# The first head pair's values: copied on chip by GpSimd instead of read back from a scratch in DRAM

## The chip, the cores and the metric

The kernel runs on one core of a Trainium2 chip. The metric is the device time of one execution in microseconds (us). Engines are named as the profile names them: PE is TensorE's matmul, PEld its weight load, DVE is VectorE, ACT is ScalarE, POOL is GpSimd, SP is SyncE, which here only waits on semaphores and issues DMAs.

## The reference, cut to what matters

A cross attention of 16 heads of 64 over 2048 queries and 1601 context rows plus one "null" key and value, followed by a feed-forward net with weights of plus and minus one. All is float32.

```
q = layer_norm(x, g_norm) @ Wq                      # 2048 x 1024
k, v = split(context @ Wkv)                         # 1601 x 1024 each, context is 1601 x 192
k = concat([null_kv[0], k]);  v = concat([null_kv[1], v])     # per head: 1602 keys
attn = softmax((q * s) @ (k * s).T)                 # s*s = 64 ** -0.5
out = layer_norm((attn @ v) @ Wout, g_out)
x = x + out;   x = x + ffn(layernorm(x))            # three layers: 512->1024->1024->256
```

The change touches only how `v` of the first two heads gets to the place from which `attn @ v` reads it.

## The kernel before, in words

**Tiling.** The 16 heads are worked through as 8 pairs of two heads, 128 columns of the values each. The 1602 keys are 13 tiles of 128 (`KT`); in the last tile (`NULL_TILE`, 12) rows 0 to 64 are context, row 65 (`NULL_ROW`) is the null key, and the rest is padding. The 2048 queries are 4 blocks of 512. A pair has 4 x 13 = 52 steps (one key tile by one query block), which go two by two through 26 cycles.

**The head.** Before the first pair, a list `HEAD` written out by hand sets the order on every engine. Among its jobs are 26 `V` jobs, two for each key tile: PE computes 128 keys by 512 value columns (`project_v`, lines 1445 to 1450), ACT copies the half from PSUM to a tile `vsb` (`evac_v`, line 873; two `vsb` buffers, one for even and one for odd key tiles), and when both halves are there, SP stores all 1024 columns to the DRAM scratch `v_scratch` (`store_v`, line 570). There the values are sorted by pair. The last tile is stored by two DMAs: its 65 rows of context (line 570) and its 62 rows of padding (line 573); row 65 of the scratch is filled early from the input `null_kv` (line 621). Between the `V` jobs PE also does the maxima over the scores of the first pair's first query blocks (line 1463), which DVE reduces (line 1167).

**Values of a pair.** A pair reads its values from a tile `vp` of 128 x 13 x 128 float32 (832 KB), one buffer for even and one for odd pairs. At the end of the head SP waits until every store has landed (`v_stored`, and `v_rest` for the 62 rows, line 635) and issues one DMA that loads `vp[0]` from the scratch (line 637). Then it enters the loop over the pairs, where the weights of the next pair (lines 531 to 533) and `vp[1]` (line 654) are loaded in the same way.

**The first cycles of a pair.** In a cycle PE does, in this order: one job of maxima ahead (line 1463), the scores of two steps (line 1597, three matmuls for each head, added onto a seed that ACT and DVE have written, lines 973 and 1289), another job of maxima, the values of the two steps of the cycle before (`values`, line 1610), and now and then a projection for the next pair (lines 1512 to 1514). ACT turns the scores into probabilities (line 993), POOL adds them up over the key tiles (`add`, line 761). In cycle 1 PE waits for `v_loaded[0]` before its first values (line 1662). The instructions of an engine run in the order in which they are written: what stands behind that wait on PE waits with it.

Of the kernel before, what the change touches and what calls it, by code (L numbers as in the profile page):

```python
# [22 lines left out]
P = 128  # L23
SEQ, DIM = 2048, 256
CTX, CDIM = 1601, 192
HEADS, HD = 16, 64
# [6 lines left out]
KT = (KEYS + P - 1) // P  # L33
KPAD = KT * P
NULL_TILE, NULL_ROW = CTX // P, CTX % P
# [215 lines left out]
def xattn_ffn_kernel(nc, x, ctx_in, mask, g_norm, null_kv, wq, wkv, wout, g_out, k0, k1, k2, s0, s1, s2, out):  # L251
    v_dram = nc.dram_tensor("v_scratch", [PAIRS, P, KT, P], F32, kind="Internal").ap()
# [5 lines left out]
    with ExitStack() as es:  # L258
# [3 lines left out]
        def sem(name):  # L262
            return es.enter_context(nc.semaphore(name))
# [5 lines left out]
        def sb(name, shape, dt=F32, region=""):  # L269
            size = 1  # L270
            for n in shape[1:]:
                size *= n
            size = (size * (1 if dt == U8 else 4) + 63) // 64 * 64
            t = nc.alloc_sbuf_tensor_at(name, shape, dt, offset=at[region])
            at[region] += size
            return t
# [47 lines left out]
        vp = [sb("vp0", [P, KT, P]), vp1]  # L324
# [7 lines left out]
        vsb = [sb(f"vsb{r}", [P, INNER], region="head") for r in range(2)]  # L332
# [83 lines left out]
        ld_wv, ld_null_k = sem("ld_wv"), sem("ld_null_k")  # L416
        init = sem("init")
        v_hi, v_lo, v_null, v_rest = sem("v_hi"), sem("v_lo"), sem("v_null"), sem("v_rest")
        ld_gn, gT_made, gcol_made = sem("ld_gn"), sem("gT_made"), sem("gcol_made")
        ident_made = sem("ident_made")  # L420
        clear_ctx = sem("clear_ctx")
# [5 lines left out]
        vh_made, vh_free = sem("vh_made"), sem("vh_free")  # L427
# [5 lines left out]
        v_loaded = [sem(f"v_loaded{u}") for u in range(2)]  # L433
# [79 lines left out]
        def pair_loop(eng, body):  # L513

            body(FIRST_PAIR, PLAN_FIRST, True, False)
            for n in range(1, PAIRS - 1):
                body((n, n // 2, n % 2), PLAN, False, False)
            body(LAST_PAIR, PLAN_LAST, False, True)
# [18 lines left out]
        def _(sp):  # L537
# [29 lines left out]
            def store_v(kt):  # L567
                sp.wait_ge(vh_free, 2 * (kt + 1))
                keys = slice(0, NULL_ROW if kt == NULL_TILE else P)
                sp.dma_start(v_dram[:, keys, kt, :].rearrange("r p d -> p r d"),  # L570
                             vsb[kt % 2][keys, :].rearrange("p (r d) -> p r d", d=P)).then_inc(v_stored[kt % 2], 16)
                if kt == NULL_TILE:
                    sp.dma_start(v_dram[:, NULL_ROW + 1:P, kt, :].rearrange("r p d -> p r d"),
                                 vsb[kt % 2][NULL_ROW + 1:P, :].rearrange("p (r d) -> p r d", d=P)).then_inc(v_rest, 16)

            def store_shift(n, qb):
                b = blocks(n, qb)
                sp.wait_ge(row_made, b + 1)
                sp.dma_start(m_dram[n, qb].rearrange("g (t w) -> (g t) w", w=P), rowbuf[qb % 2][:, :]).then_inc(shift_stored, 16)

            def spread_shift(n, qb):
                b = blocks(n, qb)
                sp.wait_ge(shift_stored, 16 * (b + 1))
                if b >= 2:
                    by_vector, by_scalar = seeds_until(KT * (b - 1) - 1)
                    sp.wait_ge(seeded_v, by_vector)
                    sp.wait_ge(seeded_a, by_scalar)
                sp.dma_start(shift[qb % 2][:, :, :], m_dram[n, qb].unsqueeze(0).broadcast_to([P, 2, QW])).then_inc(shift_set[qb], 16)
# [35 lines left out]
            for _, job in HEAD:  # L624
                if job[0] == "V" and job[1] % 2 and job[2]:
                    store_v(job[1] // 2)
                    stores += 1
                    if stores == 1:
                        spread_shift(0, 0)
                elif job[0] == "MX":  # L630
                    store_shift(0, 0)
                    stores = 0
            for r in range(2):
                sp.wait_ge(v_stored[r], 16 * ((KT + 1 - r) // 2))
            sp.wait_ge(v_rest, 16)
            sp.wait_ge(v_null, 32)
            sp.dma_start(vp[0][:, :, :], v_dram[0]).then_inc(v_loaded[0], 16)

            def load_ot(b):
                sp.dma_start(otb[:, :, :], o_dram[:, :, bass.ds(b * QW, QW)].rearrange("k p q -> p k q")).then_inc(ot_loaded, 16)  # L640
# [77 lines left out]
        def _(gp):  # L718
# [78 lines left out]
                            normalise_o(n, qb - 1)  # L797
            gp.sem_inc(sums_p, 1)
            gp.wait_ge(init, 6)
            pair_loop(gp, body)  # L800


# [19 lines left out]
        def _(act):  # L822
# [3 lines left out]
            def spare(c, j, job, pair):  # L826
# [3 lines left out]
                if job[0] in "KQ":  # L830
                    nxt, _, nu = after(pair)
                    act.wait_ge(y_job_made, at + 1)
                    if job[0] == "K":
                        cols = slice(job[2] * KCH, (job[2] + 1) * KCH)
                        act.activation(kh[nu][:, cols], ps[:, 0:KCH], ACT.Copy).then_inc(k_hi, 1)
                    else:
                        cols = slice(job[2] * QW, (job[2] + 1) * QW)
                        act.activation(qh[nu][:, cols], ps[:, :], ACT.Copy).then_inc(q_hi, 1)
                elif job[0] == "MX":
                    _, dn, qb = job  # L840
                    n = 0 if pair is None else pair[0] + dn
                    b = blocks(n, qb)
                    act.wait_ge(y_job_made, at + 1)

                    if b >= 2:
                        act.wait_ge(shift_stored, 16 * (b - 1))
                    act.activation(rowbuf[qb % 2][:, :], ps[0:8, 0:P], ACT.Copy, scale=-1.0).then_inc(row_made, 1)
                    act.wait_ge(row_made, b + 1)
                    act.sem_inc(y_job_free, 1)
                else:  # L850
                    _, dn, qb = job
                    b = blocks(pair[0] + dn, qb)
                    act.wait_ge(y_job_made, at + 1)
                    if not (is_first(pair) and b == 0):
                        act.wait_ge(s_stored, 32 * b)
                    act.activation(s_sb[:, :], ps[:, 0:SW], ACT.Copy).then_inc(s_copied, 1)
                    act.wait_ge(s_copied, b + 1)
                    act.sem_inc(y_job_free, 1)
# [9 lines left out]
            def evac_v(h):  # L868
                kt, half = h // 2, h % 2
                act.wait_ge(vh_made, h + 1)  # L870
                if half == 0 and kt >= 2:
                    act.wait_ge(v_stored[kt % 2], 16 * (kt // 2))
                act.activation(vsb[kt % 2][:, half * 512:(half + 1) * 512], ps_v[h % 2],
                               ACT.Copy).then_inc(vh_free, 1)

# [25 lines left out]
            for n, job in HEAD:  # L901
                if job[0] == "CT":
                    i = job[1]
                    tiles = min(2, KT - 2 * i)
                    cols = slice(2 * i * P, (2 * i + tiles) * P)
                    act.wait_ge(tr_made, i + 1)
                    act.activation(cT0[:, cols], ps_tr[i % 2][:, 0:tiles * P], ACT.Copy)
                    act.activation(cT1[:, cols], ps_tr[i % 2][0:C1, 2 * P:(2 + tiles) * P], ACT.Copy).then_inc(tr_free, 1)
                    if i >= CT_N - 2:
                        root()  # L910
                elif job[0] == "P":
                    high_part(*job[1:])
                elif job[0] == "XT":
                    t = 2 * job[1]
                    i = CT_N + job[1]
                    act.wait_ge(tr_made, i + 1)
                    for c in range(DC):
                        copied = act.activation(xT[:, c, t * P:(t + 2) * P], ps_tr[i % 2][:, c * 2 * P:(c + 1) * 2 * P],
                                                ACT.Copy, scale=gcol[:, c:c + 1])
                    copied.then_inc(tr_free, 1)  # L920
                elif job[0] == "V":
                    if job[2]:
                        evac_v(job[1])
                        if job[1] in (2, 4):
                            root()
                elif job[0] != "SA":
                    spare(0, n, ("MX", 0, 0) if job[0] == "MX" else (job[0], 0, job[1]), None)
                    if job == ("K", 3):
                        act.wait_ge(gcol_made, 1)
# [856 lines left out]
```

## Time and profile before

| what | value |
|---|---|
| median of 3 runs | 1304.69 us (1302.45, 1304.69, 1304.74) |
| the profiled execution, its own time | 1302.49 us |
| its span, first to last instruction | 1300.6 us |
| outside the span | 1.89 us |
| mean granted clock of TensorE | 0.996 |
| PE, ACT, POOL, DVE busy over the span | 97%, 71%, 73%, 64% |

The runs shown lie at two levels about 2.2 us apart, and the profiled execution at the lower of them. A busy PE is not PE at its peak; the share of the whole span says little about a single stage, which is why the stage of the change is read by itself.

### The profile page before, as it was taken

The numbers are of one execution on the slowest core, as the hardware profiler recorded it, in microseconds if no ns is written. First come the engines' busy times: TensorE is split into PE (matmuls) and PEld (weight loads), VectorE is DVE, ScalarE is ACT, GpSimd is POOL, SyncE is SP. The second block draws the span as 40 slices with busy tenths as digits, with TensorE's granted clock in tenths as the row PEclk, the third lists the DMA queues.
The fourth block names the chain that finished last, engine by engine and source line by source line (L and its number), as shares of the span: only waits on it lengthen the run. The fifth ranks groups of instructions, "written<-read, shape, count | busy, mean of one in ns | idle before, by whom it ended". The sixth has DMA issues, their size and how long they took to land.

```text
span 1300.6 us, 20583 instructions
## 1 busy us (share of the span) xinstructions
PE 1265.4 (97%) x7342; PEld 689.6 (53%) x7342; DVE 835.9 (64%) x1220; ACT 918.9 (71%) x1182; POOL 943.7 (73%) x479
## 2 busy tenths in 40 slices
PE   6979999999999999999999999999999989999998
PEld 4534444444444444444444444444444548787876
DVE  7475767666766767676667676666775675453532
ACT  5446878888888888898888788888888662414242
POOL 0017899999999999999999999999999831010100
PEclk9999999999999999999999999999999999999999
DMA  6340111111211121112102111211432210210000
GB/s 175 114 126 31 30 38 50 52 34 34 84 34 41 37 65 34 34 41 68 34 34 68 44 40 34 75 34 34 126 107 87 66 53 9 97 65 17 1 17 16
DMA packets 59806, 70.84 MB, mean 54 GB/s; under 512 B 14336, under 2 KB 42043, under 8 KB 59707
## 3 DMA queue, kind: packets, MB, share of 16 engines
q1 hardware_dynamic: 53851, 64.43, 15.9%
q10 hardware_dynamic: 5856, 5.11, 1.3%
q8 instruction: 60, 0.98, 0.3%
q14 instruction: 39, 0.32, 0.1%
HBM read 51.83 MB, written 17.69 MB: 53 GB/s over the span
## 4 chain that ended last, share of the span: by engine, by line
PE 91%; DVE 4%; ACT 2%; DMA 2%; issue 1%; SPq 0%; DVEq 0%; ACTq 0%
PE ps_ox L1610 29%; PE ps_s L1597 22%; PE ps_ox L1463 10%; PE ps_ox L1713 8%; PE ps_s L1713 5%; PE ps_ox L1523 4%; PE ps_s L1685 3%; PE ps_ox L1514 2%; PE ps_ox L1512 2%; PE ps_ox L1545 1%; PE ps_ox L1468 1%; PE ps_ox L1480 1%; DMA v_scratch<-vsb 1%; DVE ps_s L1289 1%; DVE acc_d L1199 1%
## 5 line engine op out<-in xcount | busy, mean ns | idle before, releaser
L993 ACT ACTIVATE prob<-ps_s,keybias 128x1024 f32<-128x1024 f32 x416 | 441.3, 1111 | 119.6 <-PE ps_s L1597 119.0
L1610 PE MATMUL ps_ox<-prob,vp 128*64 128x512 f32 x1664 | 404.7, 607 | 4.8 <-DMA vp<-v_scratch 4.8
L1167 DVE TENSOR_REDUCE mxh<-ps_ox 128x2 f32<-128x1024 f32 x249 | 305.2, 1226 | 153.5 <-PE ps_ox L1463 149.6
L761 POOL TENSOR_TENSOR acc<-acc,prob 128x1024 f32<-128x1024 f32 x163 | 390.1, 2393 | 16.5 <-ACT prob L993 14.6
L973 ACT ACTIVATE ps_s<-shift 128x512 f32<-128x512 f32 (+1 forms) x400 | 309.3, 814 | 0.0
L761 POOL TENSOR_TENSOR acc_odd<-acc_odd,prob 128x1024 f32<-128x1024 f32 x120 | 286.4, 2386 | 5.2 <-ACT prob L993 5.2
L1610 PEld LDWEIGHTS ps_ox<-prob,vp 128*64 128x64 f32 x1664 | 101.2, 136 | 194.4 <-issue 142.7
L1597 PE MATMUL ps_s<-qh,kh 64*128 64x512 f32 x832 | 174.4, 413 | 4.0 <-DVE ps_s L1289 3.2
L1463 PE MATMUL ps_ox<-kh,qh 64*128 64x512 f32 x756 | 173.7, 452 | 2.8 <-DVE mxh L1167 2.7
L1289 DVE COPY ps_s<-shift 128x512 f32<-128x512 f32 (+1 forms) x216 | 155.5, 723 | 18.4 <-ACT prob L993 18.3
L1597 PE MATMUL ps_s<-ql,kh 64*128 64x512 f32 x832 | 166.4, 392 | 0.0
L1597 PE MATMUL ps_s<-qh,kl 64*128 64x512 f32 x832 | 166.3, 392 | 0.0
L1164 DVE TENSOR_REDUCE mxh<-ps_ox 128x1 f32<-128x512 f32 x129 | 89.2, 691 | 84.7 <-PE ps_ox L1463 84.7
L1463 PEld LDWEIGHTS ps_ox<-kh,qh 64*128 64x128 f32 x756 | 72.3, 184 | 129.7 <-DVE mxh L1167 68.0
L761 POOL TENSOR_TENSOR acc<-prob 128x1024 f32<-128x1024 f32 x32 | 76.3, 2384 | 86.7 <-ACT prob L993 86.7
L806 POOL TENSOR_TENSOR cve<-cmv,epscol 128x1 f32<-128x1 f32 x24 | 5.4, 225 | 150.6 <-DVE cmv L1337 125.7
L1597 PEld LDWEIGHTS ps_s<-qh,kh 64*128 64x128 f32 x832 | 80.7, 185 | 37.3 <-DVE ps_s L1289 15.5
L1597 PEld LDWEIGHTS ps_s<-ql,kh 64*128 64x128 f32 x832 | 80.2, 185 | 16.5
L1165 DVE TENSOR_REDUCE mxh<-ps_ox 128x1 f32<-128x512 f32 x129 | 87.7, 680 | 0.0
L1597 PEld LDWEIGHTS ps_s<-qh,kl 64*128 64x128 f32 x832 | 80.3, 186 | 10.6
L761 POOL TENSOR_TENSOR acc_odd<-prob 128x1024 f32<-128x1024 f32 x30 | 71.6, 2387 | 15.2 <-ACT prob L993 15.2
L761 POOL TENSOR_TENSOR acc<-acc,acc_odd 128x1024 f32<-128x1024 f32 x30 | 71.5, 2382 | 2.4
(180 smaller groups left out, 1425.7 us busy)
## 6 DMA issues: line engine op xcount, KB each, us to landing
shift<-m_scratch SPq DMA_DIRECT2D x32, 512.0 KB, 3.7
rb<-r_scratch SPq DMA_DIRECT2D x64, 128.0 KB, 3.0
o_scratch<-o_sb SPq DMA_DIRECT2D x32, 256.0 KB, 2.0
otb<-o_scratch SPq DMA_DIRECT2D x4, 2048.0 KB, 7.8
vp<-v_scratch SPq DMA_DIRECT2D x8, 832.0 KB, 5.1
v_scratch<-vsb SPq DMA_DIRECT2D x12, 512.0 KB, 3.2
xs<-in_x SPq DMA_DIRECT2D x4, 512.0 KB, 6.7
xres<-in_x ACTq DMA_DIRECT2D x1, 2048.0 KB, 10.2
```

The source lines that it names most:

```text
L761: gp.tensor_tensor(sum_to, terms[0], terms[1], ALU.add).then_inc(sums_p, 1)
L973: act.activation(ps_s[s % S_BUFS][:, heads, :], shift[qb % 2][:, heads, :], ACT.Copy).then_inc(seeded_a, 1)
L993: act.activation(prob[:, slot(u, s), :, :], ps_s[s % S_BUFS][:, :, :], ACT.Exp, bias=keybias[:, kt:kt + 1], scale=SCALE).then_inc(p_made, 1)
L1164: dve.reduce_max(mxh[:, g, i // MXF, i % MXF:i % MXF + 1], ps[:, g, 0:MXW], AX.X).then_inc(x_half_free, 1)
L1165: dve.reduce_max(mxh[:, h, i // MXF, i % MXF:i % MXF + 1], ps[:, h, 0:MXW], AX.X).then_inc(x_free, 1)
L1167: dve.reduce_max(mxh[:, :, i // MXF, i % MXF], ps[:, :, 0:MXW], AX.X).then_inc(x_free, 1)
L1289: dve.tensor_copy(ps_s[s % S_BUFS][:, heads, :], shift[qb % 2][:, heads, :]).then_inc(seeded_v, 1)
L1463: last = pe.matmul(ps[:, g, 0:MXW], qh[u][rows(g), qt * P:(qt + 1) * P], kh[u][rows(g), chunk * MXW:(chunk + 1) * MXW], start=True, stop=True)
L1523: last = pe.matmul(ps[rows(g), :], wqp[:, k, rows(g)], xT[:, k, cols], start=(k == 0), stop=(k == DC - 1))
L1597: last = pe.matmul(ps_s[s % S_BUFS][:, g, :], left[rows(g), ks], right[rows(g), qs], start=False, stop=(right is ql[u]), skip_group_check= ...
L1610: last = pe.matmul(ps_o[qb % 2][rows(g), :], vp[u][:, kt, rows(g)], prob[:, slot(u, s), g, :], start=(kt == 0), stop=(kt == KT - 1))
L1713: last = pe.matmul(ps_f[j % 3], weights(k)[:, m * P:(m + 1) * P], part[:, k, :], start=(k == 0 and part is hi), stop=(k == depth - 1 and p ...
```

## The change

SP no longer loads `vp[0]` from the scratch. In the head, POOL waits for the first half of each key tile to be in `vsb`, and copies that tile's first 128 columns (those of pair 0) into `vp[0]`, raising a new semaphore `vp0_filled`. ACT waits for the copy of tile kt - 2 before it writes that buffer again. SP, when all stores are issued, waits for the 13 copies and issues a DMA that writes the null value into row 65 of tile 12, one partition of two times 64 floats; that DMA now raises `v_loaded[0]`. The stores to the scratch stay as they are (pairs 1 to 7 read them), and so do SP's waits for them; only now they stand behind the small DMA and in front of the loop over the pairs.

```
+        vp0_filled = sem("vp0_filled")
...
+            sp.wait_ge(vp0_filled, KT)
+            sp.dma_start(vp[0][NULL_ROW:NULL_ROW + 1, NULL_TILE, :].rearrange("a (h d) -> a h d", h=2),
+                         null_kv[1:2, :].unsqueeze(1).broadcast_to([1, 2, HD])).then_inc(v_loaded[0], 16)
             for r in range(2):
                 sp.wait_ge(v_stored[r], 16 * ((KT + 1 - r) // 2))
             sp.wait_ge(v_rest, 16)
             sp.wait_ge(v_null, 32)
-            sp.dma_start(vp[0][:, :, :], v_dram[0]).then_inc(v_loaded[0], 16)
...
             gp.sem_inc(sums_p, 1)
             gp.wait_ge(init, 6)
+            for kt in range(KT):
+                gp.wait_ge(vh_free, 2 * kt + 1)
+                gp.tensor_copy(vp[0][:, kt, :], vsb[kt % 2][:, 0:P]).then_inc(vp0_filled, 1)
             pair_loop(gp, body)
...
                 if half == 0 and kt >= 2:
                     act.wait_ge(v_stored[kt % 2], 16 * (kt // 2))
+                    act.wait_ge(vp0_filled, kt - 1)
```

## Rows read from the trace of the kernel before

**Rows 1.** Stretch of all pairs: us, busy time of each engine, PEclk, DMA share, GB/s.

```profile
103.00:1070.00 967.00, 960.57 (x5980) 462.90 (x5977) 670.95 (x881) 798.72 (x979) 917.51 (x411) 1.00 0.17 51
```

**Rows 2.** Chain of waits, 82 to 114 us: start us, us, what.

```profile
82.18 0.60 ACT vsb L873
82.81 0.34 SPq L570
83.19 8.79 DMA v_scratch<-vsb
92.13 4.47 DMA vp<-v_scratch
...
96.65 3.68 PE ps_ox L1610 x8
...
103.33 1.87 PE ps_ox L1610 x8
...
107.26 1.87 PE ps_ox L1610 x8
...
111.38 1.87 PE ps_ox L1610 x8
113.25 0.70 PE ps_ox L1512 x4
```

**Rows 3.** Who waited for whom, 88 to 104 us: us in total, times, longest.

```profile
PE ps_ox L1610 <- DMA vp<-v_scratch: 4.8, 1, 4.8
```

**Rows 4.** Stretches of 4 us behind the stall, columns as in Rows 1.

```profile
92.00:96.00 4.00, 0.00 (x0) 0.00 (x0) 1.81 (x2) 2.55 (x4) 2.34 (x1) 0.94 0.67 224
96.00:100.00 4.00, 3.35 (x8) 0.77 (x8) 0.00 (x0) 0.00 (x0) 0.00 (x0) 0.50 0.70 259
100.00:104.00 4.00, 4.00 (x22) 2.51 (x22) 1.85 (x3) 1.62 (x2) 0.43 (x1) 0.71 0.00 0
104.00:108.00 4.00, 4.00 (x26) 1.96 (x24) 3.19 (x5) 3.57 (x5) 4.00 (x2) 1.00 0.00 0
```

**Rows 5.** Instructions in order of time, 91 to 106 us, all engines.

```profile
91.00 2.12 ACT L993 ACTIVATE prob<-ps_s,keybias 128x1024 f32<-128x1024 f32 x2 [0.82 <-PE ps_s L1597]
91.47 0.41 PE L1463 MATMUL ps_ox<-kh,qh 64*128 64x512 f32 x2
93.01 1.55 ACT L973 ACTIVATE ps_s<-shift 128x512 f32<-128x512 f32 x2
93.12 0.68 DVE L1289 COPY ps_s<-shift 128x512 f32<-128x512 f32 x1
93.19 2.34 POOL L761 TENSOR_TENSOR acc_odd<-prob 128x1024 f32<-128x1024 f32 x1 [1.93 <-ACT prob L993]
...
103.57 2.39 POOL L761 TENSOR_TENSOR acc<-acc,prob 128x1024 f32<-128x1024 f32 x1 [8.04 <-ACT prob L993]
```

**Rows 6.** Instructions in order of time, SP alone.

```profile
83.19 0.34 SPq L573 DMA_DIRECT2D v_scratch<-vsb  x1
...
93.80 0.53 SPq L533 DMA_DIRECT2D wkp<-in_L_xattn_Wkv  x1
94.37 0.58 SPq L654 DMA_DIRECT2D vp<-v_scratch  x1
```

**Rows 7.** DMA issues: tile, queue, count, KB each, median us to landing.

```profile
v_scratch<-vsb SPq DMA_DIRECT2D x12, 512.0 KB, 3.2
s<-s_scratch SPq DMA_DIRECT2D x32, 4.0 KB, 1.5
v_scratch<-vsb SPq DMA_DIRECT2D x1, 248.0 KB
scol<-in_L_ffn_s SPq DMA_DIRECT2D x3, 0.5 KB, 7.4
```

**Rows 8.** Stretches with stores in flight, columns as in Rows 1.

```profile
79.00:82.00 3.00, 3.00 (x13) 1.44 (x11) 2.86 (x4) 0.60 (x1) 0.00 (x0) 1.00 1.00 267
86.00:91.00 5.00, 3.61 (x26) 2.61 (x26) 2.65 (x4) 3.67 (x5) 2.11 (x1) 0.73 0.14 42
```

**Rows 9.** POOL's groups by shape: count, busy us, mean ns, idle before.

```profile
L761 POOL TENSOR_TENSOR acc<-acc,prob 128x1024 f32<-128x1024 f32 x163 | 390.1, 2393 | 16.5 <-ACT prob L993 14.6
L768 POOL TENSOR_TENSOR o_sb<-o_sb,rb 128x512 f32<-128x512 f32 x30 | 38.6, 1285 | 0.0
L723 POOL TENSOR_SCALAR_AFFINE_SELECT ident<-ident 128x128 f32<-128x128 f32 x1 | 0.3, 295 | 0.2 <-POOL ident L721 0.2
L721 POOL MEMSET ident<- 128x128 f32 x1 | 0.2, 194 | 0.0
```

**Rows 10.** ACT in order of time in the head, and the end of it.

```profile
24.58 0.60 ACT L873 ACTIVATE vsb<-ps_s 128x512 f32<-128x512 f32 x1 [0.69 <-PE ps_s L1450]
...
30.07 0.60 ACT L873 ACTIVATE vsb<-ps_s 128x512 f32<-128x512 f32 x1 [0.66 <-DMA v_scratch<-vsb]
...
79.76 0.60 ACT L873 ACTIVATE vsb<-ps_s 128x512 f32<-128x512 f32 x1 [1.83 <-PE ps_s L1450]
```

**Rows 11.** DVE's reductions, first 92 us, then 120 to 1000 us: ns min/median/max.

```profile
L1167 DVE TENSOR_REDUCE mxh<-ps_ox x18: 1225/1226/1227, 41.5 to 92.0; 128x2 f32<-128x1024 f32 x18
...
L1167 DVE TENSOR_REDUCE mxh<-ps_ox x226: 1225/1226/1228, 122.6 to 995.5; 128x2 f32<-128x1024 f32 x113
```

More of the change, by code:

```diff
@@ L418, in xattn_ffn_kernel @@
         v_hi, v_lo, v_null, v_rest = sem("v_hi"), sem("v_lo"), sem("v_null"), sem("v_rest")
+        vp0_filled = sem("vp0_filled")
         ld_gn, gT_made, gcol_made = sem("ld_gn"), sem("gT_made"), sem("gcol_made")
@@ L632, in _ @@
                     stores = 0
+            sp.wait_ge(vp0_filled, KT)
+            sp.dma_start(vp[0][NULL_ROW:NULL_ROW + 1, NULL_TILE, :].rearrange("a (h d) -> a h d", h=2),
+                         null_kv[1:2, :].unsqueeze(1).broadcast_to([1, 2, HD])).then_inc(v_loaded[0], 16)
             for r in range(2):
@@ L636, in _ @@
             sp.wait_ge(v_null, 32)
-            sp.dma_start(vp[0][:, :, :], v_dram[0]).then_inc(v_loaded[0], 16)
             def load_ot(b):
@@ L799, in _ @@
             gp.wait_ge(init, 6)
+            for kt in range(KT):
+                gp.wait_ge(vh_free, 2 * kt + 1)
+                gp.tensor_copy(vp[0][:, kt, :], vsb[kt % 2][:, 0:P]).then_inc(vp0_filled, 1)
             pair_loop(gp, body)
@@ L872, in evac_v @@
                     act.wait_ge(v_stored[kt % 2], 16 * (kt // 2))
+                    act.wait_ge(vp0_filled, kt - 1)
                 act.activation(vsb[kt % 2][:, half * 512:(half + 1) * 512], ps_v[h % 2],
```

## The prediction, made blind

> **What bounds the kernel now.** I read the page's first part, then the busy time over the loop of all pairs: PE is busy 960.6 of 967 us and POOL 917.5, both near their end [rows 1]. PE's idle time in the whole loop is under 7 us, so a change to one load can only be worth what it does in its own stage. There I followed the chain of waits. It leaves PE at the end of the head: ACT evacuates the last half of the values, SP issues the stores, the second of them (the 62 rows of padding) holds the chain for 8.79 us, then the load of `vp[0]` for 4.47 us, and only at 96.65 PE starts the values of cycle 1 [rows 2]. The view of waits puts a price on it: PE stood 4.8 us for that load [rows 3]. The rows in order of time say what PE did before: its last maxima began at 91.47 and took 0.41, so it was ready at 91.88 [rows 5], and 96.65 - 91.88 = 4.77 is the same stall.
>
> The third thing to see is what comes behind. In the 4 us of the stall PE is idle; in the next 4 us its clock is granted at 0.50, the lower level of 1.2 GHz, and in the 4 after that at 0.71 on average, before it is back at 2.4 GHz [rows 4]. So the first values take 3.68 us for what takes 1.87 later, and from the first values to the second 103.33 - 96.65 = 6.68 us pass, where the next two distances are 3.93 and 4.12 [rows 2]. The stall thus costs twice: about 4.8 us idle, and about 2.6 us of slow clock after it.
>
> **What is removed.** SP's wait for the stores and the load are no longer in front of PE's first values. The stores stay, and SP still waits for them before the weights of pair 1 and `vp[1]`; these are issued no later than before (the load's issue goes, so some tenths earlier). The last of those weights was issued at 93.80 [rows 6] and the projection that needs them ran at 113.25 [rows 2]. If that moves up by 7 us, 12 us still lie between, so they don't become a wait.
>
> **What is added on POOL.** Thirteen copies of 128x128. No row has a copy on POOL. Below, a memset of that shape took 0.19 us; the one instruction of that shape that reads and writes took 0.30; above, two-input adds took 2.39 for 1024 columns and 1.29 for 512, so 2.2 ns a column and 0.18 fixed, which gives 0.46 for 128 [rows 9]. I take 0.30, as the nearest, and 13 x 0.30 = 3.9 us in all (bounds 2.5 and 6.0). They lie in the head, where POOL had nothing to do until the first probabilities came. Tile 12's first half is in `vsb` at 79.76 + 0.60 = 80.36 [rows 10], so the last copy ends by about 80.8, before the last store is issued at 83.19 [rows 6]. Cost: 0. Without that cover the copies would delay POOL's first add and cost their length once.
>
> ACT's new wait asks for the copy of tile kt - 2. The tightest place is the start: tile 0's first half is copied out at 25.18, its buffer written again at 30.07, after a wait for the store [rows 10]. So the copy has 4.9 us for 0.3 to 0.46, and the wait for the store ends later anyway. Behind that wait on ACT stand all other evacuations, and PE behind those; a copy would have to take over 4.9 us before anybody saw it. Cost: 0, at most some hundredths for each of 11 waits.
>
> The Trainium skill (GPSIMD Engine Reference, "Key points") warns that GpSimd shares its SBUF interfaces with VectorE, a rule against this change. The rows show DVE's reductions at 1226 ns both in the head with POOL idle and in the loop with POOL almost always busy [rows 11], so for these the trace gives the rule no price; by the rule a copy could hold another kind of DVE instruction for 0.3 us, and the sum would lose some tenths.
>
> **What is added on SP.** One wait, satisfied at 80.8, and one issue right behind the last store, whose own issue ends at 83.19 + 0.34 = 83.53 [rows 6]. SP then waits for the stores until about 92 as before [rows 2], so the extra issue is hidden. When does this half kilobyte land? That is the number that matters. Alone, a small DMA lands 1.5 us after its issue; but three of 0.5 KB issued behind the big loads took 7.4 [rows 7]. And something is in front here: while the 512 KB stores keep the 16 DMA engines fully busy and land in 3.2 us, the stretch of 86 to 91 us has a share of 0.14 at 42 GB/s, which is 2.2 engines of 16 [rows 7, 8]: the 248 KB of padding crawl through about two engines until 83.19 + 8.79 = 91.98 [rows 2]. If the null row is on these two, it lands when they are through. Lower bound: 83.53 + 1.5 = 85.0. Upper bound: 91.98 + 1.5 = 93.5. I take 92.2, directly behind the padding: it has 0.2% of its bytes, and the row of 7.4 shows that a small transfer does not overtake.
>
> The Trainium skill (DMA: Bandwidth & Descriptors, "Why a DMA increments its semaphore by 16 and not by 1") says that a DMA from SP uses the largest number of engines up to 16 that divides the slowest dimension of both sides, and the lowest-numbered ones. For 62 rows that is 2, as the trace shows; for the null row, two pieces, it is also 2, and so the same two, which no row here shows. Without the rule one might expect the row at 85.
>
> **The sum.** PE starts its first values at 92.2 in place of 96.65: 4.45 us. It was ready at 91.88, so it stands 0.3 us, and I expect no fall of the clock after that. Then the cycle: values 1.87, maxima, scores, maxima. The seeds for its scores are written at 93.01 + 1.55 = 94.56 by ACT and 93.80 by DVE, which waited for nothing of PE's stall [rows 5]; PE gets to these scores at 92.2 + 1.87 + 0.43 = 94.5. So the cycle has the usual 3.93 to 4.12; with 4.0 the second values start at 96.2, where they started at 103.33: a gain of 7.1 us, made of 4.45 and of 2.7 from the clock. POOL, the other engine near its end, gains the same: it sat idle for 8.04 us until 103.57 for the probabilities of step 4 [rows 5], and these come 7 us earlier. From there nothing waits for anything of before the stall, and both chains run to the end shifted. 1302.49 - 7.1 = 1295.4. Against the upper level of the runs, 1304.7, the same gain gives 1297.6; the median may fall at either, so I say 1296.5, between.
>
> **The rivals.** A, the null row is not held back and lands by 91.88: PE doesn't wait at all, a gain of 7.1 + 0.3 = 7.4, 1295.1 and 1297.3 by the two levels, 1296.2 between. The 7.4 us of the small loads speak against it; the time is nearly the same, so it hardly matters.
>
> B, the row pays its own 1.5 us behind the padding and lands at 93.5. Then PE is idle 1.6 us; with the clock still up the gain is 3.1 + 2.7 = 5.8, and with the clock down as before 3.1 alone. 1297.8 to 1300.5.
>
> C, the head start is given back: POOL, at 917.5 of 967 us, or the ring of probabilities sets the pace, and the loop ends when it did. For this POOL would have to have idle time later that the shift doesn't move; but before the long stretch it is idle for 8 us at this very place [rows 5], so I give it little. Gain 0 to 2, 1302.5 to 1304.7 or a little less.
>
> D, slower: the null row lands later than the whole load did. It decides from 96.65 on, each us late costs one. If the two engines served it last, after the weights and `vp[1]` that SP issues behind it (issued at 94.37 and 0.58 long [rows 6], and a load like that takes about 4.5, so 99.4), PE starts 2.8 us later than now: 1305.3 to 1307.5. Against it: it is issued nine us before those.
>
> **Chances.** Forecast 0.63, A 0.14, B 0.12, C 0.08, D 0.03. What a measurement here can tell from no change is about 0.2%, 2.6 us. The forecast, A and B all lie beyond it: 0.88 faster (most of B); C gives 0.09 the same with B's rest; D 0.03 slower. The range: the forecast by both levels is 1295.4 to 1297.6, A reaches down to 1295.1, B up to 1300.5; with the bounds of the cycle (0.1 to 0.2) and the runs' own spread I say 1293.8 to 1300.5, which leaves C and D out.
>
> **What would show it.** Thirteen POOL copies of about 0.3 us between 25 and 81; PE's first values (line 1610) at 92 to 92.5 with 1.87 us and not 3.68; the granted clock at 1.00 from 92 to 104; the second values near 96.2; POOL's third add near 96.4; weights of pair 1 issued at 92.1. I am wrong if PE waits for the null row past 93.5, if the clock falls anyway, or if the first cycles are 7 us early and the end of the span is not.

## The result, and the profile after

The changed kernel takes 1299.09 us (median of 8 runs, 1295.26 to 1300.25), the kernel before 1304.14 us (median of 8, 1302.45 to 1304.81). The ratio is 0.9957, with a 95% interval of 0.9944 to 0.9969: faster by 0.43%, some 5 us. The profiled execution took 1300.25 us, with a span of 1298.2; its span is 2.4 us shorter than that of before, and of the 8 runs it is the longest. With eight runs the kernel before shows no two levels of time, as three runs had suggested, but a spread of 2.4 us with times all along it (1302.45, 1302.99, 1303.41, 1303.64, and four from 1304.64 to 1304.81).

The chain of waits behind the head, as in [rows 2]:

```profile
82.76 0.60 ACT vsb L880
...
94.12 3.14 PE ps_ox L1617 x8
...
99.30 1.87 PE ps_ox L1617 x8
...
103.32 1.87 PE ps_ox L1617 x8
```

No DMA stands in it any more: it runs from ACT's last evacuation over one of ACT's seeds, PE, and one of DVE's maxima back to PE. The second values start at 99.30 where they started at 103.33; as the head itself ended 0.58 us later than in the execution of before (82.76 against 82.18), the stage is shorter by 4.6 us, from 21.15 to 16.54. But PE got to its first values only at 94.12, not at 92.2, and they took 3.14 us, not 1.87. The clock says why. First, the same stretches ahead of [rows 4] in the kernel before (columns as in [rows 1]):

```profile
84.00:88.00 4.00, 3.57 (x16) 2.25 (x16) 1.94 (x3) 3.21 (x6) 0.00 (x0) 0.66 0.31 78
88.00:92.00 4.00, 2.49 (x23) 1.81 (x22) 2.74 (x5) 3.18 (x4) 2.38 (x1) 0.91 0.14 40
```

and the five stretches from 84 to 104 us after the change:

```profile
84.00:88.00 4.00, 3.00 (x16) 2.02 (x16) 2.46 (x4) 3.41 (x5) 0.00 (x0) 0.80 0.35 88
88.00:92.00 4.00, 2.61 (x18) 1.89 (x16) 2.70 (x4) 2.55 (x3) 2.36 (x1) 0.50 0.14 41
92.00:96.00 4.00, 4.00 (x16) 1.82 (x16) 1.79 (x3) 3.38 (x4) 1.07 (x1) 0.50 0.22 60
96.00:100.00 4.00, 4.00 (x26) 1.82 (x24) 1.94 (x4) 1.86 (x3) 1.67 (x2) 0.92 0.66 216
100.00:104.00 4.00, 4.00 (x26) 1.96 (x24) 3.10 (x5) 3.63 (x5) 4.00 (x2) 1.00 0.00 0
```

The column before the last two is the granted clock: 0.50 is 1.2 GHz, 1.00 is 2.4. A stretch of 4 us at a mean of c held (1 - c) x 8 us at the lower level. Before, that makes 2.7 and 0.7 us in front of the stall, and 0.5, 4.0 and 2.3 from the stall on, 10.2 in all; after, 1.6 + 4.0 + 4.0 + 0.6, again 10.2. The time at the lower clock did not go with the stall. In this execution it only moved.

Around where it begins PE stood twice, in both kernels alike, for DVE's maxima. In order of time, first in the kernel before, then in the changed one (the brackets hold the idle time before, and what ended it):

```profile
84.09 0.50 PE L1463 MATMUL ps_ox<-kh,qh 64*128 64x512 f32 x2 [1.52 <-DVE mxh L1167]
...
89.40 0.63 PE L1468 MATMUL ps_ox<-kh,qh 64*128 64x66 f32 x8 [1.39 <-DVE mxh L1167]
```

```profile
84.67 0.50 PE L1470 MATMUL ps_ox<-kh,qh 64*128 64x512 f32 x2 [1.52 <-DVE mxh L1174]
...
89.92 1.06 PE L1475 MATMUL ps_ox<-kh,qh 64*128 64x66 f32 x8 [1.39 <-DVE mxh L1174]
```

What was added is all there. POOL's copies, and SP in order of time from the last stores on:

```profile
L805 POOL COPY vp<-vsb x13: 293/293/445, 25.7 to 81.0; 128x128 f32<-128x128 f32 x13
```

```profile
83.77 0.34 SPq L574 DMA_DIRECT2D v_scratch<-vsb  x1
84.15 5.71 SPq L635 DMA_DIRECT2D vp<-in_L_xattn_null_kv  x1
92.69 0.39 SPq L532 DMA_DIRECT2D wqp<-in_L_xattn_Wq  x1
```

Thirteen copies of 0.29 us, the last begun at 81.0, before the last store. The small DMA of the null row kept SP for 5.71 us, which the prediction did not have; SP was through with its waits at 92.69, where it issued the load at 92.13 before, with the head 0.58 us earlier.

From the second values on, the shift stays: taking the start times of PE's value matmuls with the same number in both traces, those after the change lie 3.7 to 3.9 us ahead at each tenth of the loop, until 1.1 us is lost at 1038 (last section).

### The profile page after: what moved, and what is told of

Read it like the earlier page. It is cut to its first block, busy times and chain, and to the rows that moved or that the text cites. A ratio compares the mean times of both kernels' runs of the same rounds, so it can differ in the third digit from the quotient of the medians.

```text
span 1298.2 us, 20596 instructions
## 1 busy us (share of the span) xinstructions
PE 1267.6 (98%) x7342; PEld 691.0 (53%) x7342; DVE 836.1 (64%) x1220; ACT 918.5 (71%) x1182; POOL 947.3 (73%) x492
## 4 chain that ended last, share of the span: by engine, by line
PE 93%; DVE 3%; ACT 2%; issue 1%; DMA 1%; SPq 0%; DVEq 0%; ACTq 0%
PE ps_ox L1617 29%; PE ps_s L1604 23%; PE ps_ox L1470 10%; PE ps_ox L1720 8%; PE ps_s L1720 5%; PE ps_ox L1530 4%; PE ps_s L1692 3%; PE ps_ox L1519 2%; PE ps_ox L1521 2%; PE ps_ox L1552 1%; PE ps_ox L1475 1%; PE ps_ox L1487 1%; PE ps_s L1452 1%; DVE acc_d L1206 1%; DVE obuf L1417 1%
```

## The experiments

To compare executions whose heads differ by some tenths, the table gives the time from the start of ACT's last evacuation to PE's second values, both from the chain of waits of the profiled execution, and the time at the lower clock between 84 and 104 us, worked out as above. Medians are of 4 to 12 runs; the change again, in the last two rows, ran once each. Each ratio is to runs of the kernel before that were taken along with it (their medians lie between 1303.97 and 1304.67), so a ratio says more than the distance of two medians in the table.

| kernel | median us | ratio to before (95%) | evacuation to second values | us at lower clock |
|---|---|---|---|---|
| before | 1304.14 | | 21.15 | 10.2 |
| the change | 1299.09 | 0.9957 (0.9944 to 0.9969) | 16.54 | 10.2 |
| change, gaps filled | 1297.19 | 0.9947 (0.9935 to 0.9959) | 14.01 | 0 |
| before, padding spread | 1297.95 | 0.9950 (0.9938 to 0.9962) | 14.94 | 6.9 |
| before, gaps filled | 1303.56 | 0.9994 (0.9985 to 1.0004) | 20.67 | 6.8 |
| change, null row late | 1299.30 | 0.9963 (0.9951 to 0.9975) | 16.79 | 10.2 |
| change, gaps filled, padding spread | 1295.92 | 0.9940 (0.9926 to 0.9953) | 12.79 | 0 |
| before, gaps and stall filled | 1301.10 | 0.9980 (0.9971 to 0.9988) | 18.47 | 0 |
| before, gaps filled, padding spread | 1296.67 | 0.9944 (0.9932 to 0.9957) | 13.35 | 0 |
| change, copies eightfold | 1296.92 | 0.9947 (0.9933 to 0.9960) | 13.99 | 3.4 |
| the change again, first | 1297.98 | | 15.44 | 6.9 |
| the change again, second | 1297.66 | | 15.47 | 6.8 |

**The change with PE's gaps filled.** Unused matmuls on PE, into a bank that is free there: six behind the head, six at the end of cycle 0.

```
+            def fill(count):
+                for _ in range(count):
+                    pe.matmul(ps_o[1], chi0[:, 0:P], whi[0][:, 0:QW], start=True, stop=True)
+            pe.wait_ge(y_job_free, HEAD_Y)
+            fill(6)
...
+                    if first and c == 0:
+                        fill(6)
```

> The changed kernel, with 12 matmuls more whose results nobody reads: 6 on PE right behind the head, where it stood 1.52 us, and 6 at the end of cycle 0, where it stood 1.39 us. Theory 1 (the clock fell because of these two gaps, not because of the load that the change removed): the half-clock stretch of 10.24 us behind the head is gone, the first values start at 92.3 to 93 us and the second 4 us later, the span is 1293.3 to 1294.5, the time 1295.3 to 1296.5, ratio to before 0.993 to 0.994, and the runs lie closer together than those of the change. Theory 2 (the clock falls there whatever PE does in the gaps): the half-clock stretch stays, ratio 0.995 to 0.997 as for the change.

The lower clock is gone between 84 and 104 us. In order of time, then two of the stretches:

```profile
82.61 1.67 PE L1594 MATMUL ps_ox<-whi,chi 128*128 128x512 f32 x6
...
92.33 1.94 PE L1623 MATMUL ps_ox<-prob,vp 128*64 128x512 f32 x8 [1.28 <-DMA vp<-in_L_xattn_null_kv]
...
96.24 1.94 PE L1623 MATMUL ps_ox<-prob,vp 128*64 128x512 f32 x8
```

```profile
88.00:92.00 4.00, 3.04 (x26) 2.00 (x24) 2.86 (x5) 3.42 (x5) 2.38 (x1) 1.00 0.14 42
92.00:96.00 4.00, 3.67 (x24) 1.91 (x24) 2.18 (x4) 2.30 (x4) 2.37 (x1) 1.00 0.44 122
```

PE is ready at 92.33 - 1.28 = 91.05, stands for the null row until 92.33, and then goes at full speed. This is the course that the prediction had drawn, with PE's start 0.13 us from where it put it: 14.01 against 21.15 is a gain of 7.1 us. The median, 1297.19, missed the range of theory 1 (1295.3 to 1296.5) and its ratio lies within the change's interval, so the runs alone don't part the two; the stretches do. The five runs of this kernel lie within 1.6 us, the eight of the change within 5.0. The two gaps were filled together: which of them matters more, no run shows.

**The kernel before, with the padding spread.** Values through DRAM as ever; only the 62 rows are stored by two DMAs.

```
-                    sp.dma_start(v_dram[:, NULL_ROW + 1:P, kt, :].rearrange("r p d -> p r d"),
-                                 vsb[kt % 2][NULL_ROW + 1:P, :].rearrange("p (r d) -> p r d", d=P)).then_inc(v_rest, 16)
+                    for pad in (slice(NULL_ROW + 1, NULL_ROW + 49), slice(NULL_ROW + 49, P)):
+                        sp.dma_start(v_dram[:, pad, kt, :].rearrange("r p d -> p r d"),
+                                     vsb[kt % 2][pad, :].rearrange("p (r d) -> p r d", d=P)).then_inc(v_rest, 16)
...
-            sp.wait_ge(v_rest, 16)
+            sp.wait_ge(v_rest, 32)
```

> The kernel before, with the load of vp from the scratch, but the 62 rows of padding stored by two DMAs of 48 and 14 rows. Theory 1 (the stall came from the padding alone, which crawled through about two DMA engines until 92): the last store lands by about 86.5, the load is issued there and lands by about 91.5, PE's stall of 4.8 us shrinks to 0 to 0.5, and the kernel gains what the change gained, ratio 0.993 to 0.997. Theory 2 (the way through DRAM itself costs the stall): PE still waits 3 us or more for the load, ratio 0.998 to 1.000.

SP in order of time, and PE's first values:

```profile
84.02 1.53 SPq L574 DMA_DIRECT2D v_scratch<-vsb  x2
87.81 0.35 SPq L638 DMA_DIRECT2D vp<-v_scratch  x1
...
93.96 1.94 PE L1611 MATMUL ps_ox<-prob,vp 128*64 128x512 f32 x8
```

The load is issued at 87.81 and not at 92.13 [rows 2], 4.3 us earlier (theory 1 had it at 86.5), and PE does not wait for it at all (no idle time stands at its values; the lower clock had made it late itself). Ratio 0.9950: a gain that can't be told from the change's, without one copy on chip. So the stall came from 62 rows that crawled, not from the way through DRAM; what that way costs a PE that is not late is shown below, 0.6 us.

**The kernel before, with the gaps filled**, by the same 12 matmuls.

> The kernel before with the same 12 matmuls in the same two gaps, the load of vp unchanged. Theory 1 (the gaps lower the clock right behind the head, the stall lowers it again after 95): the half-clock stretch of 3.4 us from 85.3 is gone, PE's stall grows by the time won there, the stretch behind 95 stays, gain 0 to 1 us, ratio 0.999 to 1.000. Theory 2 (the gaps alone lower the clock, the stall does not): both stretches go, gain 2.5 us or more, ratio 0.998 or less.

```profile
91.79 4.46 DMA vp<-v_scratch
...
96.30 3.68 PE ps_ox L1616 x8
...
102.52 1.87 PE ps_ox L1616 x8
```

```profile
92.00:96.00 4.00, 0.00 (x0) 0.00 (x0) 0.54 (x1) 1.29 (x2) 2.27 (x1) 0.78 0.75 245
96.00:100.00 4.00, 3.71 (x10) 0.86 (x10) 0.00 (x0) 0.00 (x0) 0.00 (x0) 0.50 0.64 239
```

The first drop is gone, the one behind the stall stays, and PE only waits longer for the same landing. Gaps and stall are two causes of a low clock, each enough by itself here: the gaps without the stall in the kernel before with the padding spread, the stall without the gaps in this one. The gain, 0.5 us, is within what can be told from none.

**The kernel before, with gaps and stall filled.** 22 unused matmuls more, into another free bank, in front of the wait for the load.

```
                     if c:
                         if c == 1:
+                            if first:
+                                for _ in range(22):
+                                    pe.matmul(ps_o[0], chi0[:, 0:P], whi[0][:, 0:QW], start=True, stop=True)
                             pe.wait_ge(v_loaded[u], 16 * (half + 1))
```

> The kernel before with the 12 unused matmuls in the gaps and 22 more in cycle 1, in front of the wait for the load: the load and its landing at about 96.3 stay, only PE is not idle until then. Theory 1 (the stall cost twice, and the second part, about 2.6 us, was the clock): no half-clock stretch behind 94, the first values take 1.9 us and not 3.7, the second follow 4 us later and not 6.2; the shift against the kernel before grows from 0.8 us (gaps filled alone) to 2.8 to 3.4, ratio 0.9975 to 0.998. Theory 2 (the slow first cycle came from the late data, not from the clock): shift stays at 0.8 us or less, ratio 0.999 to 1.000.

```profile
90.28 5.29 PE L1670 MATMUL ps_ox<-whi,chi 128*128 128x512 f32 x22
...
96.08 1.94 PE L1616 MATMUL ps_ox<-prob,vp 128*64 128x512 f32 x8 [0.51 <-DMA vp<-v_scratch]
```

The load lands when it did, and the first values still take 1.94 us and not 3.68: 18.47 against 20.67, so the clock that the stall had cost is 2.2 us. The second values start 3.3 us ahead of the kernel before (100.06 against 103.33), where theory 1 had 2.8 to 3.4. With that, and nothing moved but idle time, the kernel is faster by 0.20% (0.12 to 0.29).

**The change with the null row late.** SP issues its DMA behind the waits for the stores.

```
-            sp.wait_ge(vp0_filled, KT)
-            sp.dma_start(vp[0][NULL_ROW:NULL_ROW + 1, NULL_TILE, :] ...
             for r in range(2):
                 sp.wait_ge(v_stored[r], 16 * ((KT + 1 - r) // 2))
...
             sp.wait_ge(v_null, 32)
+            sp.wait_ge(vp0_filled, KT)
+            sp.dma_start(vp[0][NULL_ROW:NULL_ROW + 1, NULL_TILE, :] ...
```

> The changed kernel, but SP issues the DMA of the null row behind its waits for the stores, at about 92 us. Theory 1 (a small DMA on quiet queues lands 1.5 to 2 us after its issue): it lands at 93.5 to 94.2; in an execution with the low clock PE gets to its first values at 94 and loses nothing, in one with the clock up it stands 1.5 to 2 us; ratio 0.995 to 0.998, 0 to 2 us above the change. Theory 2 (the row takes as long as the whole load did): first values at 96.6, nothing left of the gain, ratio 0.999 to 1.000.

```profile
92.41 1.75 DMA vp<-in_L_xattn_null_kv
...
94.20 3.04 PE ps_ox L1617 x8
```

On quiet queues half a kilobyte lands 1.75 us after its issue begins. PE, at the lower clock and late in this execution too, stood 0.4 us for it. This is rival B made on purpose, and it costs 0.25 us against the profiled execution of the change (16.79 against 16.54); the median is 0.2 us higher, which can't be told from none.

**The change with gaps filled and padding spread**, both edits from above.

> The changed kernel with the 12 unused matmuls in PE's two gaps, and the padding stored by two DMAs of 48 and 14 rows. Theory 1 (the null row waited behind the padding store: with the gaps filled PE stood 1.28 us for it until 92.3): its DMA is no longer held up on SP for 5.7 us, it lands by 88, PE does not wait for it at all and starts its first values at about 91, 1.3 us earlier than with the gaps filled alone; ratio to before 0.993 to 0.9945, the fastest of all. Theory 2 (the row is late for another reason, its own way): PE still waits about 1 us, ratio as with the gaps filled alone, 0.9947.

```profile
83.20 1.49 SPq L575 DMA_DIRECT2D v_scratch<-vsb  x2
84.73 0.64 SPq L636 DMA_DIRECT2D vp<-in_L_xattn_null_kv  x1
86.98 0.40 SPq L532 DMA_DIRECT2D wqp<-in_L_xattn_Wq  x1
...
90.88 1.94 PE L1624 MATMUL ps_ox<-prob,vp 128*64 128x512 f32 x8
```

The same small DMA now keeps SP for 0.64 us in place of 5.71, SP is through with all its waits at 86.98, and PE starts its first values at 90.88 without a wait. So the null row had stood behind the padding. The stage is 1.2 us shorter than with the gaps filled alone, and the median of this kernel, 1295.92 us, is the lowest of all here.

**The kernel before with gaps filled and padding spread.**

> The kernel before, values through DRAM as ever, with the 12 unused matmuls in the gaps and the padding stored by two DMAs of 48 and 14 rows. Theory 1 (the way through DRAM costs only the 4.5 to 5 us of the load itself, issued at about 87.5): it lands at 92 to 92.6, PE waits 1 to 1.6 us, ratio 0.994 to 0.9955, as good as the change with the gaps filled. Theory 2 (without the copies on chip part of the stall comes back): PE waits 3 us or more, ratio 0.996 or above.

```profile
87.70 4.51 DMA vp<-v_scratch
...
92.26 1.94 PE ps_ox L1617 x8
```

Through DRAM, but early: the load lands at 92.2 and PE waits 0.6 us for it, less than either theory had. A wait of 1 to 1.6 us fits a PE that is ready at 91.05, as with the gaps filled in the change; here the head ended 0.6 us later (82.90 against 82.30), and PE was ready at 92.26 - 0.61 = 91.65. The stage is 0.56 us longer than that of the version on chip with the same two edits (13.35 against 12.79), and the medians are 0.75 us apart, with intervals that overlap. That is what the copies on chip are worth once the padding does not crawl: half a microsecond to three quarters, by one execution of each and by runs that overlap.

**The change with each copy made eight times**, one after the other.

```
+                for i in range(7):
+                    gp.tensor_copy(vp[0][:, kt, :], vsb[kt % 2][:, 0:P]).then_inc(again, 1)
+                    gp.wait_ge(again, 7 * kt + i + 1)
                 gp.tensor_copy(vp[0][:, kt, :], vsb[kt % 2][:, 0:P]).then_inc(vp0_filled, 1)
```

> The changed kernel with each of POOL's 13 copies made eight times, one after the other: 91 copies more, about 27 us and more on POOL. Theory 1 (the copies lie in time in which POOL and both vsb buffers have nothing else to do): nothing changes, ratio 0.995 to 0.997 as for the change, head no longer than before by more than 0.6 us. Theory 2 (POOL's reads of vsb hold up ACT, DVE or the stores): the head gets longer by some us, 13 x 2 us at most, ratio 0.998 or above.

```profile
L806 POOL COPY vp<-vsb x91: 295/296/444, 25.5 to 83.0; 128x128 f32<-128x128 f32 x91
```

ACT's first and last evacuation lie apart by 57.82 us (24.76 to 82.58), in the change by 57.76 (25.00 to 82.76) and before by 57.60. In all twelve profiled executions, with and without copies, it is 57.3 to 57.9 us, so 91 copies more can't be told from none in the head. The ratio, 0.9947, lies just below the 0.995 to 0.997 that theory 1 gave, and its interval overlaps with the change's. This execution was at the lower clock for 3.4 us only, and its chain shows what the change does then, without any filler:

```profile
92.60 1.94 PE ps_ox L1620 x8
...
96.57 1.87 PE ps_ox L1620 x8
```

Evacuation to second values 13.99, the sum of the prediction (21.15 - 7.1 = 14.05) within a tenth. That is as short as with the gaps filled and no time at the lower clock (14.01): in both PE stood for the null row, 0.33 us here and 1.28 there, so the 3.4 us delayed nothing.

**The change itself, twice more.**

> The changed kernel itself once more, for the clock behind the head. Theory 1 (the gaps in PE put the clock at risk, and how long it stays down differs from one execution to the next): a half-clock stretch begins at 85 to 87 us and lasts 3 to 10 us; when it is 3 us the second values start at 96 to 97 and the span is 1293 to 1295, when it is 10 us they start at 99 and the span is 1296 to 1298. Theory 2 (the change always costs the long stretch): 10 us and 99 again.

> The same kernel a second time: as for the first, and under theory 1 the two need not agree.

The first of them:

```profile
92.25 3.05 PE ps_ox L1617 x8
...
97.34 1.87 PE ps_ox L1617 x8
```

```profile
84.00:88.00 4.00, 3.62 (x16) 2.33 (x14) 1.70 (x3) 2.95 (x5) 0.00 (x0) 0.57 0.26 68
88.00:92.00 4.00, 2.65 (x22) 1.89 (x22) 2.72 (x4) 3.21 (x5) 2.37 (x1) 0.90 0.13 37
92.00:96.00 4.00, 4.00 (x16) 1.44 (x16) 1.98 (x3) 2.50 (x4) 2.35 (x1) 0.67 0.42 92
```

Neither 3 nor 10 us but 6.9 in two pieces, second values at 97.34, span 1296.0; the second agrees with it (97.24, 1295.7). Neither of the two cases that were written down, but between them, and not the long stretch of theory 2. With the profiled execution of the change, and that with the eightfold copies, the lower clock lasted 3.4, 6.8, 6.9 and 10.2 us, and the stage 13.99, 15.47, 15.44 and 16.54: from 3.4 to 6.9 to 10.2 the stage gets longer. The head also starts and ends at slightly different times: of the 2.0 us between the second values of the profiled execution and of the first repeat (99.30 and 97.34), 0.9 lie in the end of the head (82.76 and 81.90) and 1.1 in the stage.

## Why the prediction held, and which term was off

**Direction and time: right, and in part by luck.** 1299.09 us lies in the stated range of 1293.8 to 1300.5 and 2.6 us above the point; faster by over 0.2% was right. But the forecast by itself, 1295.4 to 1297.6, was missed. The time lies where rival B had been put (1297.8 to 1300.5), and not by B's cause, a null row at 93.5: the range was wide enough for a loss that it held for another reason. Of the three signs of being wrong, one came, "if the clock falls anyway". The profiled execution's stage gained 4.6 us where the sum said 7.1; the two repeats gained 5.7.

**The stall: right.** PE does not stand for the load any more. That the way through DRAM itself was not the cause is what the prediction had said by its rows (the padding on about two engines until 92, [rows 7, 8]), and spreading the padding shows it: with the load kept, a gain that can't be told from the change's.

**The clock: the mis-sized term.** "It was ready at 91.88, so it stands 0.3 us, and I expect no fall of the clock after that", worth 2.7 us. As a price of the stall the term is sound: filling the stall, with the gaps filled already, gave 2.2 us back. What it left out is that the clock had fallen once already before the stall, and that PE's two gaps of 1.52 and 1.39 us lie behind the same head in the changed kernel. In all seven profiled executions with these gaps the clock fell there, between 84.2 and 87.2 us, and in none of the five with the gaps filled. With them the changed kernel had 3.4 to 10.2 us at the lower clock, by execution. Where it stayed down for 10.2 us, 2.5 of the 2.7 us were lost, and PE, which the prediction had ready at 91.88, came to its first values at 94.12; where for 3.4 us, 7.1 us came out. The row for it, a granted clock of 0.66 from 84 to 88 us, was there to be read in the kernel before, and the stretch of 86 to 91 us in [rows 8] has 0.73; I read the clock only behind the stall. What decides between 6.8 and 10.2 in the same kernel, and 3.4 with the copies made eightfold, stays open: no run here tells these executions apart by anything that came before.

**The null row: right.** I took 92.2; where PE was early enough to see it, with the gaps filled, it landed at 92.3, as SP's wait for the padding ended (its next issue is at 92.24); with the padding spread as well, PE no longer waited for it. The Trainium skill (DMA: Bandwidth & Descriptors, "Why a DMA increments its semaphore by 16 and not by 1") gives two engines, and the same two, for 62 rows and for a row in two pieces. The runs agree with that, and with its 16 and 14 engines for 48 and 14 rows: with the gaps filled, SP's next issue behind its waits then comes at 86.98 in place of 92.24. Which engines they are, no run shows. Rival A, a row that is not held back, did not happen; B, made on purpose, cost 0.25 us, not the 1.3 to 4 it was priced at, since PE was late itself.

**POOL, ACT, SP: right.** 0.293 us a copy against 0.30 taken, hidden, and hidden still when made eightfold. The warning of the Trainium skill (GPSIMD Engine Reference, "Key points") about interfaces shared with VectorE names DVE instructions in a 2-port perf mode or with two SBUF inputs. DVE's maxima here have one input, in PSUM, so they put no price on it; 104 copies where there were 13 left them at 1.23 us each and the head as long as it was, within the 0.6 us by which executions differ.

**Carried to the end: right, but for one loss.** The shift of 3.9 us behind the first cycles is 3.7 at 981 us; rival C did not happen. In the profiled execution another 1.1 us went at 1038, below.

## What to carry to other kernels

Before moving a transfer out of DRAM, ask how many DMA engines the transfer in front of it uses: a remainder of 62 rows that was split off a tile of 128 took 8.8 us where 128 rows took 3.2, and cutting it into 48 and 14 gave a gain that can't be told from that of the whole change. An idle stretch of PE can cost twice, once as idle and once as clock (4.8 and 2.2 us here); when a stall is removed, look whether other gaps nearby still put the clock down, since then the second part does not come back. And a DMA of half a kilobyte behind a slow one need not land in a time of its own: here it landed with the slow one, 8.6 us after its issue began, and 1.75 us after it when nothing was in front.

## What had not been expected of the hardware

SP stood 5.7 us in the issue of a DMA of 0.5 KB (5.69 to 5.71 us in all five executions of that order), while the padding store in front of it was under way, and 0.64 us when that store was spread, 0.65 when it had landed. An issue can thus block the engine that issues; here nothing was queued behind it but waits.

The clock can also fall late in the loop. In the profiled execution of the change, the last stretches of the pairs:

```profile
1034.00:1038.00 4.00, 2.50 (x14) 0.68 (x10) 4.00 (x2) 3.13 (x3) 3.86 (x2) 1.00 0.91 302
1038.00:1042.00 4.00, 3.56 (x14) 1.76 (x16) 3.81 (x6) 1.86 (x2) 3.86 (x2) 0.59 0.60 223
```

```profile
1038.44 0.56 PE L1604 MATMUL ps_s<-qh,kh 64*128 64x512 f32 x2 [1.94 <-DVE ps_s L1296]
```

PE stands for DVE's seeds there in all twelve profiled executions, for 1.94 to 1.98 us, and behind it the clock fell in seven of them and not in five. In this one the shift of PE's values goes from 3.76 to 2.62 us, a loss of 1.1 us. The seven are kernels with the copies and kernels with the load, so the fall does not hang on the change, but the loss is nearly a quarter of its gain. It may be a part of why runs of one kernel differ by 2 us and more; that is not shown, since all three profiled executions of the changed kernel had it.
